# The next pair's second product moved ahead of a pair's last product

**Profiler page.** The page is one execution under the profiler, slowest core; times in us unless marked ns, Lnnn a source line. Parts: engine busy times, 40 slices in busy tenths (PEclk is TensorE's granted clock), DMA queues, the critical chain, the costliest instruction groups (busy, mean ns, idle before and its releaser), DMA issues.

```text
span 1192.6 us, 21346 instructions; the slowest of 8 cores (1177.9 to 1192.6 us)
## 1 busy us (share of the span) xinstructions
PE 1127.5 (95%) x5650; PEld 547.1 (46%) x5650; DVE 845.5 (71%) x1417; ACT 803.4 (67%) x1348; POOL 467.2 (39%) x362
## 2 busy tenths in 40 slices
PE   3997999999999999999999999999889999999994
PEld 2443455656665544444444444444334444444441
DVE  6675663745645766878787888888888878787834
ACT  5554677777777845667776767667456777777784
POOL 4136080430701504445665445565002334443322
PEclk9998999999999999999999999999999999999998
DMA  9998465462829995676667766667934646363434
GB/s 228 200 187 182 144 172 174 137 183 96 180 80 222 187 202 166 189 224 201 212 177 214 221 200 204 199 199 228 258 100 72 108 76 82 61 105 54 89 54 88
DMA packets 190051, 189.52 MB, mean 159 GB/s; under 512 B 65648, under 2 KB 163952, under 8 KB 188976
## 3 DMA queue, kind: packets, MB, share of 16 engines
q1 hardware_dynamic: 146400, 115.54, 35.0%
q0 software_dynamic: 21632, 38.81, 21.1%
q10 hardware_dynamic: 21904, 33.82, 8.3%
HBM read 120.66 MB, written 81.82 MB: 170 GB/s over the span
## 4 chain that ended last, share of the span: by engine, by line
PE 72%; DMA 10%; DVE 6%; issue 5%; ACT 3%; POOL 2%; ACTq 1%; SPq 0%; DVEq 0%; POOLq 0%
PE ps L436 27%; PE ps L894 18%; PE ps L1546 14%; PE ps L1525 9%; DMA gd<-gsl 4%; DMA Gp<-gd 3%; POOL acc L361 2%; PE ps L1538 1%; DMA xf<-xin 1%; PE ps L1639 1%; DMA Vc<-vv 1%; DVE acc L1116 1%; ACTq L531 1%; DVE Sc L781 1%; DVE st L603 1%
## 5 line engine op out<-in xcount | busy, mean ns | idle before, releaser
L361 POOL TENSOR_TENSOR acc<-acc,sq 128x1024 f32<-128x1024 f32 x80 | 214.8, 2685 | 190.2 <-ACT sq L762 182.2
L436 PE MATMUL ps<-lnA,Kc 128*128 128x384 bf16 (+1 forms) x1344 | 248.7, 347 | 14.0 <-ACT tp L552 12.4
L894 PE MATMUL ps<-Vc,Gp 128*128 128x512 bf16 x1024 | 228.0, 379 | 5.7 <-DVE yR L1205 5.6
L436 PEld LDWEIGHTS ps<-lnA,Kc 128*128 128x128 bf16 x1344 | 131.5, 99 | 129.4 <-issue 23.5
L894 PE MATMUL ps<-Vc,Sc 128*128 128x512 bf16 x768 | 172.4, 379 | 3.2 <-ACT yR L1036 3.1
L894 PEld LDWEIGHTS ps<-Vc,Gp 128*128 128x128 bf16 x1024 | 99.7, 99 | 124.7 <-issue 10.4
L436 PE MATMUL ps<-lnB,Kc 128*128 128x385 bf16 (+1 forms) x896 | 146.5, 326 | 0.8 <-ACT tp L552 0.8
L698 DVE TENSOR_TENSOR tu<-ps,tu 128x384 f32<-128x384 f32 (+2 forms) x80 | 46.5, 584 | 131.8 <-PE ps L436 128.8
L762 ACT ACTIVATE sq<-Gp 128x1024 f32<-128x1024 bf16 x112 | 116.4, 1048 | 29.5 <-POOL acc L361 29.5
L1525 PE MATMUL ps<-xk,Wk_sb 128*128 128x512 bf16 x512 | 114.4, 381 | 5.5 <-ACT rk L1689 5.5
L894 PEld LDWEIGHTS ps<-Vc,Sc 128*128 128x128 bf16 x768 | 74.2, 98 | 97.1 <-issue 9.8
(11 more groups left out here) (194 smaller groups left out, 1825.4 us busy)
## 6 DMA issues: line engine op xcount, KB each, us to landing
Gp<-gd SPq DMA_DIRECT2D x16, 2048.0 KB, 13.2
gd<-gst ACTq DMA_DIRECT2D x64, 384.0 KB, 3.6
xres<-xin SPq DMA_DIRECT2D x32, 512.0 KB, 4.4
out<-xres SPq DMA_DIRECT2D x32, 512.0 KB, 7.6
out<-yb POOLq DMA_DIRECT2D x30, 512.0 KB, 5.7
xa<-xin SPq DMA_DIRECT2D x28, 512.0 KB, 6.9
Kc<-kT POOLq DMA_DIRECT2D x16, 512.0 KB, 24.1
gd<-gsl ACTq DMA_DIRECT2D x16, 512.0 KB, 9.7
```

Of the source, the lines that this page charges most:

```text
L361: e.tensor_tensor(out=acc, in0=acc, in1=sqb[i % 2], op=ALU.add).then_inc(ac, 1)
L436: m = e.matmul(o[:, 0:n], kblock(s, j, d), x[:, d * w:d * w + n], start=(first and d == 0), stop=(d == 3), skip_group_check=True)
L894: m = e.matmul(o, a(j), vspan(s, j), start=(first and j == 0), stop=(j == KP - 1), skip_group_check=True)
```

**Timings so far.**

| what | value |
| --- | --- |
| median of 3 runs | 1191.68 us (1191.45 to 1194.58) |
| the profiled execution | 1193.63 us |
| span of its slowest core (core 3) | 1192.6 us |
| spans of the 8 cores | 1177.9 to 1192.6 us |
| TensorE busy over the span | 1127.5 us, 95% |
| VectorE, ScalarE, GpSimd busy | 71%, 67%, 39% |
| value stage's first and last product start | 434.9 and about 850 us |
| halo matmuls of one pair | 1.02 us |
| load of a pair's gelu values, issue to landing | 13.2 us median |

**Task.**

```python
def attn(inputs, K, V):                       # inputs (4, 8192, 1024), K and V (4096, 1024)
    g = gelu(einsum('bld,sd->bls', inputs, K))            # exact gelu
    w = g / norm(g, axis=-1, keepdims=True) * sqrt(4096)
    return einsum('bls,sv->blv', w, V)

def ffn(x, W_r, W_k, W_v, mu_r, mu_k):
    x_prev = x shifted by one row
    xr = mu_r * x + (1 - mu_r) * x_prev
    xk = mu_k * x + (1 - mu_k) * x_prev
    return sigmoid(xr @ W_r) * (relu(xk @ W_k) ** 2 @ W_v)

x = x + layernorm(attn(layernorm(x), K, V))
x = x + layernorm(ffn(layernorm(x), ...))
```

**Change tried.** In the loop over the pairs of the TensorE program, T1 of a pair was the first product of its own iteration. Now it is issued in the iteration before, behind B11 of the same pair and ahead of the earlier pair's T4. Its waits go with it, with the counts of the next pair. The order was T1, B21, (halo), T2, B22, T3, next B11, T4; it is now B21, (halo), T2, B22, T3, next B11, next T1, T4. The other engines' programs are the same.

```diff
@@ -930,12 +930,6 @@
             for q in range(NP):
                 left, mid, right = bank(q % 2), bank(4 + q % 2), bank(2 + q % 2)
                 if q > 0:
-                    e.wait_ge(gmix, 4 * q + 1)
-                    if q >= 2:
-                        e.wait_ge(t12, q - 1)
-                    else:
-                        e.wait_ge(s12, NG)
-                    product(q, mid, sc(0), T1, True).then_inc(q5, 1)
                     if q >= 2:
                         e.wait_ge(t11, q - 1)
                     else:
@@ -971,6 +965,12 @@
                     else:
                         e.wait_ge(g21, NG - 2)
                     product(q + 1, bank((q + 1) % 2), part(q + 1, 0, 0), B11, True).then_inc(q1, 1)
+                    e.wait_ge(gmix, 4 * q + 5)
+                    if q >= 1:
+                        e.wait_ge(t12, q)
+                    else:
+                        e.wait_ge(s12, NG)
+                    product(q + 1, bank(4 + (q + 1) % 2), sc(0), T1, True).then_inc(q5, 1)
                 e.wait_ge(t22, q + 1)
                 product(q, left, part(q, 1, 1), T4, False).then_inc(q4, 1)
```

**After the run.** Run time went up by 1.5%.

The changed kernel took 1216.25 and 1207.59 us; two further executions, 1311.60 and 1373.28 us, had all cores of one die at a granted clock of 0.83 to 0.91 and are left out of the ratio. The ratio to the kernel before is 1.0152 (95% interval 1.0112 to 1.0192). On 1192.06 us, the median of the four executions of the kernel before, that is 18 us slower. The profiled execution is the one of 1216.25 us, the slower of the two, and its slowest core, core 3, spans 1215.2 us.

The account below looks back on a forecast made before the run. TensorE was taken as almost always busy in the value stage, with a loop through the other engines nearly as long. 0.9 us over 14 pairs, some 12 us, was taken as 8: 1199.5 us, between 1187 and 1211.

Parts of the forecast that it names:

- T4's wait would go: Value stage, TensorE ahead of T4: the sum gets 3.46 us more, so its 5.6 us wait may go.
- B22 would wait for T1's copy: Value stage, TensorE ahead of B22: ScalarE's T1 copy comes too late, so B22 waits 1 to 2 us in many pairs.
- The loop over two pairs: Value stage, T4's end through load, T1's copy and products to T4: 53.6 us, 26.8 a pair against about 25.9 now.
- the cut from 12 to 8 us: Value-stage loop: part of the chain is mere order and may close up, old waits fall away; 8 us taken.
- the one rate for all pairs: Value-stage loop: 0.9 us a pair, applied over 14 pairs, some 12 us.
- The other side: Value stage: copies follow T4 at once, load lands sooner, 5.6 and 3.1 us waits vanish; 1184 us; faster by over 0.3%: 0.21.

**Why the prediction was right, and 10 us short.**

The value product of a pair of row tiles consists of seven block products on TensorE, 3.46 us each. The change moved one of them, T1 of the next pair, ahead of T4, the last product of a pair. B22 is the product that takes the bank of T1 after ScalarE has copied it. The value stage's time is that from its first to its last product, as the mean of the eight cores in one profiled execution.

**The main cause.** T4 frees the buffer for the next load but one, so load and T4 form a loop over two pairs: T4, the 2 MB load, squares and block sums of that pair, the row work on ScalarE, VectorE and GpSimd, then a gate in the TensorE program (T1's copy ahead of B22, or the folded squares ahead of the small sums), and from that gate to T4 again. T1 used to stand outside the stretch from gate to T4, and now stands inside it, 3.46 us more per turn. Before the change the loop was an estimated 50.1 us long (35.9 us from T4's end to the end of T1's copy, and 14.2 us from there to T4's end), against 51.3 us that two pairs took; after it, two pairs took 54.2 us. The number that shows the cause: with the load cut from 2 MB to 128 KB, and the order of all programs kept, the changed kernel's value stage took 418.1 us in place of 437.2, and the two kernels were 3.0 us apart there in place of 19.6. In whole times they were 0.4% apart in place of 1.5%.

**T4's wait would go.** The prediction let TensorE's wait for the sum ahead of T4 fall away. Right: it fell from 5.6 to 1.3 us. This gain is already inside the net loss of 19.6 us.

**B22 would wait for T1's copy, 1 to 2 us in many pairs.** The place was right, the size low: 11 waits of up to 4.9 us, 22.9 us in all on the slowest core, and 17.8 us on the mean of the eight. The copy stands in ScalarE's program behind the copy of T4's result and the row work that follows, about 7.4 us. The Trainium skill ("TensorE: Matmul & The Clock Gate", section "Architectural detail: the array is 16× 32×32, not 1× 128×128") says that ScalarE and VectorE work through their queues strictly in order. The runs agree: with a free buffer for the copy but its old place in the order, 17.0 us of waits stayed; with the place changed too, 1.3 us. But taking this wait away brought back only a little over half of the loss (1.0062 in place of 1.0152): a wait of 10.0 us for the folded squares stood in its place.

**The loop over two pairs, 53.6 us, against 51.8 us now: 0.9 us a pair, 12 us in all, of which 8 were taken.** The loop was right, and its length nearly so: over the twelve pairs between the second and the fourteenth T4, two pairs took 54.2 us after the change and 51.3 us before it (from the issue times of the loads that T4 releases, mean of eight cores). That is 1.4 us a pair. Two terms missed. The first is the cut from 12 to 8 us, on the ground that part of the chain is mere order and might close up. It did not. The second is the one rate for all pairs. In pairs 2 to 9, which carry halo matmuls, the growth was 0.94 us a pair, just as the sum had it. In pairs 10 to 13, where TensorE's own work is 1.02 us shorter and a loop of the same length costs that much more, it was 2.4 us a pair: 9.6 of the 17.1 us of these twelve pairs. In two of these late pairs VectorE also works on the halo row, and B22 waited 4.9 and 4.8 us for T1's copy; with the short load, and the same halo row, no such wait was over 1.9 us.

The sum also had no term for the clock. Behind waits of 2.60, 4.91 and 4.80 us on the slowest core the granted clock fell, and three B22s took 5.30 to 6.20 us in place of 3.61, 6.5 us in all. And two of that core's loads took 15.7 us to land, where the prediction took 13.8 us from issue to use.

**How near it was.** The ratio puts the changed kernel at 1210.2 us, 0.8 us inside the upper end of the forecast range of 1187 to 1211 us, and one of its two executions, 1216.25 us, lies outside. The direction and the loop were reasoned; that the time still fell inside the range is partly luck.

**The other side, 1184 us.** It asked that the copies follow T4 at once and that the load land sooner. Moving both copies up gave 1201.9 us, and the short load alone 1194.7 us. Even then the change bought nothing: B22 still waits for T1's copy in the pairs without halo matmuls, 6.7 us in all.

**What stays open.** Of the difference left with short loads (3.0 us) the six waits are the likely source; that was not taken apart. The short load also takes traffic away: the slowest core moved 162.0 MB in place of 189.5. The kernel before, with the same short loads, gained 0.3%, which bounds what less traffic is worth there, but in the changed kernel the two effects were not separated. A third buffer for the loads, which would open the loop, was not tried: it needs 16 KB per partition, and between the buffers of this stage the kernel's layout leaves 2 KB.

**What to carry to other kernels.**

A product moved ahead of the one that frees a buffer also delays whatever that buffer's release starts. Before such a move, follow the release once around, through the load and every engine, back to the next gate, and compare the loop's length with the TensorE work of as many iterations as it spans. What the move adds beyond the slack between the two is lost in every turn. Do this for each kind of iteration: where TensorE has less work, the slack is smaller. Here the move added 3.46 us to a loop over two pairs that had an estimated 1.2 us of slack, and two pairs took 2.9 us longer. When cutting one branch of a loop brings a new wait and only part of the time back, shorten what all branches share.

**What was not expected of the hardware.**

- A wait of 2.60 us on a TensorE that was busy for 40.85 of the 45 us around it was followed by matmuls at a lower clock (B22 in 5.30 us), and a wait of 2.71 us in another place was not (3.61 us). Both waits of 4.9 and 4.8 us were followed by it. It was so on all eight cores of the profiled execution; the shortest wait with slow matmuls behind it was 2.23 us. The Trainium skill ("TensorE: Matmul & The Clock Gate", section "Part 1: The HAM clock gate", "What's actually happening") says that the throttled rate is the default and that activity releases it; the granted clock of 0.74 behind the first wait, between windows of 0.98 and 1.00, agrees.
- In the value stage the spans of the cores spread with the loop: 415.5 to 419.9 us in the kernel before, 430.6 to 449.1 us after, and 417.3 to 419.1 us with the short load. A kernel timed by its slowest core pays the upper end.
- A buffer address that is not next to the row's left half cost nothing that can be seen: with the second right half (an operand in two pieces in every other pair) the VectorE instruction that scales the row took 1279 ns in the mean, against 1278 ns in the changed kernel without it, and the whole time was 1.0135 of the kernel before, against 1.0152.
